# A four-block hybrid layer in eight chunks: the steps of each engine in another order

### What is the reference?

```python
def reference(x, ...):                       # x: (1, 2048, 256)
    x = x + attn_a(layernorm(x))             # retention, 16 heads, with its own SwiGLU (682 hidden)
    x = x + ffn(layernorm(x))                # gate/up/down with integer weights, 704 hidden
    x = x + attn_b(layernorm(x))             # selective scan, 16 states per feature
    x = x + ffn(layernorm(x))                # the same feed-forward again
    return x

def attn_a(x):
    h = layernorm(x) * n1w + n1b
    scores = (q @ k.T) * decay               # causal decay mask per head, no softmax
    ret = group_norm(scores @ v)
    x = x + (silu(h @ wg) * ret) @ wo
    h2 = layernorm(x) * n2w + n2b
    return x + (silu(h2 @ w1) * (h2 @ w2)) @ w3

def ffn(x):
    W = (wq - 128.0) * scale[:, None]        # integers 0..31 less 128, for gate, up and down
    return (silu(x @ Wg.T) * (x @ Wu.T)) @ Wd.T

def attn_b(x):
    delta = softplus((x @ xp_dt.T) @ dt.T + dtb)
    # h_t = exp(delta_t * A) * h_{t-1} + delta_t * u_t * B_t ;  y_t = sum_n h_t * C_t + u_t * D
```

### What does the change do?

Each engine gets the same operations with the same waits and buffers, in another order. The cut between steps is moved as well: TensorE's step now begins in the middle of f1 (gate_up 3) and no longer at f2's first down, so many pieces carry an index that is one chunk further back, although they stand at the same place in the stream. `pe_step` therefore runs for one step more, and the point from which TensorE uses the flag lies earlier in the stream: f1 of chunk 1 from gate_up 3 on and f2 of chunk 1 now stand behind it.

Below are the parts in which the order itself differs most; the other engines' lists are laid out anew in the same manner.

```diff
         def pe_step(pe, i, low):
+            pe_gate_up(pe, i - 2, f1, 3, True)
+            pe_down(pe, i - 2, f1, 0)
...
+            pe_gate_up(pe, i - 2, f2, 0, low)
...
+            pe_gate_up(pe, i - 2, f2, 5, low)
+            pe_values_turn(pe, i - 1)
+            pe_collect(pe, i - 3, 3)
             pe_down(pe, i - 2, f2, 0)
             pe_down(pe, i - 2, f2, 1)
-            pe_collect(pe, i - 3, 4)
             pe_down(pe, i - 2, f2, 2)
             pe_down(pe, i - 2, f2, 3)
             pe_down(pe, i - 2, f2, 4)
             pe_down(pe, i - 2, f2, 5)
             pe_ret_turn(pe, i - 1)
+            pe_collect(pe, i - 3, 4)
+            pe_collect(pe, i - 3, 5)
             pe_project(pe, i - 1)
             pe_norm_turn(pe, i - 2, n4)
-            pe_collect(pe, i - 3, 5)
             pe_norm_turn(pe, i - 1, n2)
             pe_state_inputs(pe, i - 2)
             pe_collect(pe, i - 3, 6)
+            pe_gate_up(pe, i - 1, f1, 0, True)
             pe_norm_turn(pe, i, n1)
-            pe_gate_up(pe, i - 1, f1, 0, True)
             pe_steps_size(pe, i - 2)
             pe_gate_up(pe, i - 1, f1, 1, True)
...
-            pe_gate_up(pe, i - 1, f2, 0, low)
...
         def dve_step(dve, i):
...
             dve_gate(dve, i - 2, f1, 0)
             dve_up(dve, i - 2, f1, 0)
-            dve_carry(dve, i - 2, 1)
+            if i == 2:
+                dve_wide(dve, 1)
             dve_steps_size(dve, i - 3)
             dve_scan_back(dve, i - 4)
+            dve_norm_stats(dve, i - 4, n5)
             dve_gate(dve, i - 2, f1, 1)
-            dve_norm_stats(dve, i - 4, n5)
+            if i == 2:
+                dve_wide_spread(dve)
             dve_up(dve, i - 2, f1, 1)
...
             dve_gate(dve, i - 2, f1, 4)
-            if i == 2:
-                dve_wide_spread(dve)
...
         def pool_step(pool, i):
+            pool_norm_split(pool, i - 2, n2)
+            pool_collect(pool, i - 4, 7)
+            pool_norm_split(pool, i - 1, n1)
+            pool_norm_stats(pool, i - 4, n5)
+            pool_residual(pool, i - 2)
+            pool_drive(pool, i - 3, 0)
+            pool_drive(pool, i - 3, 1)
+            pool_drive(pool, i - 3, 2)
+            if i == 2:
+                pool_wide_spread(pool)
+            pool_collect(pool, i - 3, 0)
+            pool_collect(pool, i - 3, 1)
+            pool_norm_stats(pool, i - 2, n3)
...
-            pool_norm_stats(pool, i - 3, n5)
-            pool_drive(pool, i - 2, 0)
-            pool_drive(pool, i - 2, 1)
-            if i == 1:
-                pool_wide_spread(pool)
-            pool_residual(pool, i - 1)
-            pool_collect(pool, i - 2, 0)
...
                 with pe.If(wide > 0):
-                    for i in range(3, CHUNKS + 3):
+                    for i in range(3, CHUNKS + 4):
                         pe_step(pe, i, True)
                 with pe.Else():
-                    for i in range(3, CHUNKS + 3):
+                    for i in range(3, CHUNKS + 4):
                         pe_step(pe, i, False)
```

More of the change, by code:

```diff
@@ L1082, in pe_step @@
         def pe_step(pe, i, low):
+            pe_gate_up(pe, i - 2, f1, 3, True)
+            pe_down(pe, i - 2, f1, 0)
+            pe_norm_turn(pe, i - 4, n5)
+            pe_keys(pe, i - 1)
+            pe_gate_up(pe, i - 2, f1, 4, True)
+            pe_down(pe, i - 2, f1, 1)
+            pe_gate_up(pe, i - 2, f1, 5, True)
+            pe_keys_values(pe, i - 1, 0)
+            pe_down(pe, i - 2, f1, 2)
+            pe_scan_skip(pe, i - 3)
+            pe_gate_up(pe, i - 4, f3, 0, low)
+            pe_down(pe, i - 2, f1, 3)
+            pe_gate_up(pe, i - 4, f3, 1, low)
+            pe_down(pe, i - 2, f1, 4)
+            pe_down(pe, i - 2, f1, 5)
+            pe_collect(pe, i - 3, 0)
+            pe_keys_values(pe, i - 1, 1)
+            pe_gate_up(pe, i - 4, f3, 2, low)
+            pe_gates(pe, i - 1)
+            pe_outer(pe, i - 1)
+            pe_gate_up(pe, i - 4, f3, 3, low)
+            pe_scores(pe, i - 1, 0, 0)
+            pe_gate_up(pe, i - 4, f3, 4, low)
+            pe_norm_turn(pe, i - 2, n3)
+            pe_collect(pe, i - 3, 1)
+            pe_gate_up(pe, i - 4, f3, 5, low)
+            pe_scores(pe, i - 1, 0, 1)
+            pe_states(pe, i - 1)
+            pe_down(pe, i - 4, f3, 0)
+            pe_gate_up(pe, i - 2, f2, 0, low)
+            pe_collect(pe, i - 3, 2)
+            pe_down(pe, i - 4, f3, 1)
+            pe_gate_up(pe, i - 2, f2, 1, low)
+            pe_scores(pe, i - 1, 1, 0)
+            pe_values(pe, i - 1, 0)
+            pe_down(pe, i - 4, f3, 2)
+            pe_gate_up(pe, i - 2, f2, 2, low)
+            pe_scores(pe, i - 1, 1, 1)
+            pe_down(pe, i - 4, f3, 3)
+            pe_down(pe, i - 4, f3, 4)
+            pe_gate_up(pe, i - 2, f2, 3, low)
+            pe_down(pe, i - 4, f3, 5)
+            pe_gate_up(pe, i - 2, f2, 4, low)
+            pe_values(pe, i - 1, 1)
+            pe_gate_up(pe, i - 2, f2, 5, low)
+            pe_values_turn(pe, i - 1)
+            pe_collect(pe, i - 3, 3)
             pe_down(pe, i - 2, f2, 0)
             pe_down(pe, i - 2, f2, 1)
-            pe_collect(pe, i - 3, 4)
             pe_down(pe, i - 2, f2, 2)
@@ L1101, in pe_step @@
             pe_collect(pe, i - 3, 7)
+            pe_gate_up(pe, i - 1, f1, 2, True)
             pe_queries(pe, i)
[L1103 to L1132, removed]
-            pe_gate_up(pe, i - 1, f2, 0, low)
[L1134 to L1150, removed]
         def act_first(act):
@@ L1160, in act_step @@
         def act_step(act, i):
[L1161 to L1168, removed]
-            if i == 1:
-                act_weights(act, 5)
-            if i == 1:
-                act_weights(act, 6)
+            act_norm_turn(act, i - 2, n3)
+            act_decay(act, i - 3, 7)
+            act_gate_up(act, i - 4, f3, 5)
+            act_gate_up(act, i - 2, f2, 0)
+            act_decay(act, i - 3, 8)
+            act_gate_up(act, i - 2, f2, 1)
+            act_decay(act, i - 3, 9)
+            act_gate_up(act, i - 2, f2, 2)
+            act_decay(act, i - 3, 10)
+            act_gate_up(act, i - 2, f2, 3)
+            act_decay(act, i - 3, 11)
             if i == 1:
                 act_weights(act, 7)
[L1175 to L1190, removed]
             act_gate_up(act, i - 2, f2, 4)
-            act_decay(act, i - 3, 12)
             act_values(act, i - 1)
@@ L1195, in act_step @@
             act_group_norm(act, i - 1)
+            act_norm_twice(act, i - 1)
+            act_decay(act, i - 3, 12)
+            act_ret_turn(act, i - 1)
+            act_norm_apply(act, i - 2, n4)
             act_decay(act, i - 3, 13)
-            act_ret_turn(act, i - 1)
-            act_decay(act, i - 3, 14)
-            act_norm_apply(act, i - 2, n4)
             act_norm_turn(act, i - 2, n4)
@@ L1202, in act_step @@
             act_norm_apply(act, i - 1, n2)
-            act_decay(act, i - 3, 15)
+            act_decay(act, i - 3, 14)
             act_norm_turn(act, i - 1, n2)
             act_norm_round(act, i - 1, n2)
+            act_decay(act, i - 3, 15)
             act_norm_apply(act, i, n1)
@@ L1208, in act_step @@
             act_state_inputs(act, i - 2)
+            act_gate_up(act, i - 1, f1, 0)
             act_norm_turn(act, i, n1)
+            act_steps_size(act, i - 2)
             act_norm_round(act, i, n1)
-            act_gate_up(act, i - 1, f1, 0)
-            act_steps_size(act, i - 2)
             act_steps_exp(act, i - 2)
-            if i == 1:
-                act_weights(act, 8)
             act_gate_up(act, i - 1, f1, 1)
@@ L1223, in act_step @@
             act_norm_turn(act, i - 3, n5)
-            act_keys(act, i)
             act_gate_up(act, i - 1, f1, 4)
             act_decay(act, i - 2, 1)
+            act_keys(act, i)
             act_gate_up(act, i - 1, f1, 5)
             act_decay(act, i - 2, 2)
+            act_keys_values(act, i, 0)
             act_gate_up(act, i - 3, f3, 0)
+            act_decay(act, i - 2, 3)
+            act_gate_up(act, i - 3, f3, 1)
+            act_decay(act, i - 2, 4)
+            act_gate_up(act, i - 3, f3, 2)
+            act_keys_values(act, i, 1)
+            act_gates(act, i)
+            act_decay(act, i - 2, 5)
+            act_norm_apply(act, i - 1, n3)
+            if i == 1:
+                act_weights(act, 8)
+            act_gate_up(act, i - 3, f3, 3)
+            if i == 0:
+                act_weights(act, 5)
+            if i == 0:
+                act_weights(act, 6)
+            act_decay(act, i - 2, 6)
+            act_gate_up(act, i - 3, f3, 4)
         def dve_first(dve):
@@ L1233, in dve_first @@
             dve_prepare(dve, 1)
+            dve_clear(dve)
             dve_weights(dve, 0)
-            dve_clear(dve)
             dve_tables(dve)
@@ L1241, in dve_step @@
         def dve_step(dve, i):
+            dve_scan(dve, i - 4, 7)
+            dve_score(dve, i - 2, 2)
+            dve_gate(dve, i - 5, f3, 5)
```

(189 more changed lines are left out.)

### Where does the old version spend its time?

How to read it: one execution, slowest core, us unless ns; L and a number is a source line. 1 busy time by engine, 2 the same in 40 slices (tenths; PEclk the granted TensorE clock), 3 DMA queues, 4 the chain that set the end, 5 groups by cost and what they waited for, 6 DMA issues and landing times.

```text
span 738.6 us, 12077 instructions
## 1 busy us (share of the span) xinstructions
PE 603.6 (82%) x4416; PEld 540.2 (73%) x4416; DVE 549.7 (74%) x1169; ACT 351.1 (48%) x723; POOL 407.5 (55%) x358
## 2 busy tenths in 40 slices
PE   0663988899699989998799979996999788956637
PEld 0542977798588968897689869985998678845526
DVE  4565657499669996899789967997799759846633
ACT  3322312755176437653755456554755355435311
POOL 0111030388466765775668565765677468847940
PEclk9965979899899997999999969999999789976858
DMA  8500000221022122212031203210311131222100
GB/s 317 189 1 0 2 0 1 88 72 59 17 88 72 30 72 88 59 44 72 22 110 58 72 9 109 72 48 10 117 53 44 35 109 59 79 63 96 54 32 16
DMA packets 26925, 46.85 MB, mean 63 GB/s; under 512 B 2800, under 2 KB 9456, under 8 KB 26736
## 3 DMA queue, kind: packets, MB, share of 16 engines
q1 hardware_dynamic: 26864, 46.05, 19.2%
HBM read 43.68 MB, written 2.36 MB: 62 GB/s over the span
## 4 chain that ended last, share of the span: by engine, by line
PE 53%; DVE 23%; ACT 8%; issue 8%; POOL 6%; DMA 2%; SPq 1%; POOLq 0%; DVEq 0%; ACTq 0%
PE bank L304 27%; PE bank L356 10%; DVE hbuf L961 5%; PE bank L522 5%; PE bank L423 4%; PE bank L322 3%; DVE hid L782 2%; DVE n_stats L730 2%; POOL n_rstd L990 2%; PE bank L450 2%; DVE hid L788 1%; ACT gated L758 1%; DVE ret_rstd L902 1%; DMA raw_w<-w_dram 1%; ACT bank L660 1%
## 5 line engine op out<-in xcount | busy, mean ns | idle before, releaser
L961 DVE TENSOR_TENSOR_SCAN hbuf<-bank,hstate,hbuf 128x256 f32<-128x256 f32 x256 | 177.6, 736 | 34.7 <-ACT bank L660 29.1
L1017 POOL TENSOR_TENSOR hbuf<-du,b_rep 128x1024 f32<-128x1024 f32 x64 | 151.6, 2375 | 60.7 <-PE bank L522 43.6
L660 ACT ACTIVATE bank<-delta,a_neg 128x256 f32<-128x256 f32 x256 | 111.8, 470 | 98.3 <-DVE hbuf L961 98.1
L1029 POOL TENSOR_TENSOR hbuf<-hbuf,c_rep 128x1024 f32<-128x1024 f32 x64 | 152.1, 2376 | 5.2
L304 PE MATMUL bank<-in_f_hi,gu_hi 128*128 128x256 f32 x384 | 113.7, 322 | 9.6 <-DVE hid L788 4.8
L990 POOL TENSOR_TENSOR n_rstd<-n_var,cst 128x2 f32<-128x2 f32 (+1 forms) x40 | 30.5, 763 | 134.5 <-DVE n_var L735 100.1
L304 PE MATMUL bank<-in_f_lo,gu_hi 128*128 128x256 f32 x384 | 101.5, 291 | 0.0
L782 DVE SCALAR_TENSOR_TENSOR hid<-hid,bank 128x256 f32<-128x256 f32 x144 | 59.1, 411 | 54.5 <-ACT hid L580 54.0
L356 PE MATMUL bank<-dn_int,hid 128*128 128x256 f32 x384 | 95.2, 389 | 3.3 <-issue 3.3
L304 PEld LDWEIGHTS bank<-in_f_hi,gu_hi 128*128 128x128 f32 x384 | 76.3, 199 | 17.2 <-DVE hid L788 7.2
L522 PE MATMUL bank<-cst,hbuf 128*128 128x128 f32 x512 | 77.9, 303 | 13.3 <-POOL hbuf L1029 13.3
(11 more groups left out here) (161 smaller groups left out, 1325.7 us busy)
## 6 DMA issues: line engine op xcount, KB each, us to landing
c_rep<-bc_dram SPq DMA_DIRECT2D x64, 256.0 KB, 3.4
b_rep<-bc_dram SPq DMA_DIRECT2D x64, 256.0 KB, 3.8
xr<-x_dram SPq DMA_DIRECT2D x8, 256.0 KB, 5.3
out_dram<-xr SPq DMA_DIRECT2D x8, 256.0 KB, 2.2
raw_w<-w_dram SPq DMA_DIRECT2D x2, 768.0 KB, 10.1
raw_gu<-w_gu_dram SPq DMA_DIRECT2D x2, 768.0 KB, 12.0
raw_qkvg<-w_qkvg_dram SPq DMA_DIRECT2D x2, 512.0 KB, 5.9
cst<-consts_dram SPq DMA_DIRECT2D x1, 1024.0 KB, 8.3
```

Source lines behind the costliest of these rows:

```text
L660: nc.scalar.activation(banks[6][:, ft * T:(ft + 1) * T], delta[:, c % 2, ft, :], ACT.Exp, scale=a_neg[:, k:k + 1]).then_inc(decay_made, 1)
L961: nc.vector.tensor_tensor_scan(h, banks[6][:, ft * T:(ft + 1) * T], h, hstate[:, n, ft:ft + 1], ALU.mult, ALU.add).then_inc(scanned, 1)
L1017: nc.gpsimd.tensor_tensor(hbuf[:, g % 3], du[:].unsqueeze(1).to_broadcast([P, 2, FT, T]), b_rep[:, g % RING].unsqueeze(2).to_broadcast([P, ...
L1029: nc.gpsimd.tensor_tensor(h, h, c_rep[:, g % RING].unsqueeze(2).to_broadcast([P, 2, FT, T]), ALU.mult).then_inc(outs_made, 1)
```

### How long did it take before?

| | before |
|---|---|
| time, median of 3 | 740.38 us (739.88 to 742.38) |
| profiled execution | 740.38 us, its span 738.6 us |
| TensorE matmuls busy | 603.6 us (82%) |
| VectorE busy | 549.7 us (74%) |
| GpSimd busy | 407.5 us (55%) |
| ScalarE busy | 351.1 us (48%) |
| TensorE busy from 200 to 270 us / 550 to 620 us | 66.0 of 70 us / 62.1 of 70 us |
| TensorE busy from 50 to 100 us / 680 to 738 us | 34.1 of 50 us / 35.1 of 58 us |
| transposes that sum up the scan (L522, 64 collects of 8) | 77.9 us |

### What happened to the run time?

The kernel now needs 4.7% more time.

The kernel became slower: 774.94 us (774.5 to 776.33, 4 runs) against 740.23 us, a ratio of 1.0466 with a 95% interval of 1.0442 to 1.049. That is 34.7 us more.

What follows compares the result with a forecast made beforehand. The prediction took TensorE to bound the middle of the run, busy over 90% from 200 to 620 us. Its sum was 740.4 - 3.7 - 5 - 2 = 729.7 us, so 730 us, range 715 to 744.

Steps and rivals of the forecast that it cites:

- The steady part gains 2 us: Steady part: two collects fill the in_attn_lo wait, 10.5 us in all; most returns as waiting for gated; 2 us counted.
- The operations keep their durations: Whole kernel, unstated in the prediction: its sum has no term for operations getting longer or shorter.
- The residual add ahead of the all-reduce gives 3.7 us: Head, chunk 0: residual add goes before the flag's all-reduce, so VectorE's 3.7 us wait for it comes back.
- Half of the low-part products are gone, worth 5 us: Step 3, f2 of chunk 1: if the flag is zero, 24 products of 0.283 us go, 6.8 us, 5 counted.
- Nothing changes in the tail: Tail: no gain counted, since its scan alternates between VectorE and GpSimd as before.
- The strongest way to slower, 751 us: N2 gap and other engines' orders cost 1.2 us each per chunk, 19 us against 8.7 gained: 751 us; slower: 0.17.

### Why was the prediction wrong?

The forecast was 730 us, a gain of 10 us; the kernel took 774.9 us, 34.7 us more than before.

**Main cause.** In each steady chunk VectorE's short group-norm operations, which read two tensors from SBUF or work on SBUF alone, stood still behind two GpSimd operations of 2.35 us instead of one, on the way to TensorE's next turn. With the root's values in PSUM and every engine's order left as the change made it, the kernel took 738.8 us instead of 774.9 us, and each of the root's Newton operations took at most 197 ns while GpSimd worked beside it. The same edit on the old order brought 723.5 us instead of 739.4 us. So the stalls cost 36 us in the new order and 16 us in the old: 20 of the 34.7 us lost. The other 15 us (738.8 against 723.5 us) are the new order without those stalls. Up to the projection of chunk 2 it is 3.4 us behind, in the five chunks from there to chunk 7 it takes 76.4 us each against 73.2 us, and the tail is 4 us shorter. In one such chunk TensorE waits 6.7 us against 4.3 us and is busy 70.2 us against 68.9 us, at a mean granted clock of 0.96 against 0.98. Which line of the new order makes it was not isolated and stays open; moving TensorE's collect 5 back to its old place, with the root in PSUM, changed the time by only 1.1 us.

**What the stalls cost beyond their own length.** From the end of its sum of squares to the scaling of the gated retention, the group norm took 7.5 us in a chunk with two stalls and 3.3 us without: 4.2 us. But a steady chunk of the new order took 81.9 us on average with the stalls and 76.4 us with the root in PSUM, 5.5 us less: TensorE was busy 72.0 us in the one, at a mean granted clock of 0.92 to 0.94, and 69.7 us in the other, at 0.96 to 0.98. The old order shows the same, 76.5 and 73.2 us a chunk, with TensorE busy 70.2 us (0.92 to 0.97) and 68.1 us (0.98 to 1.00). In the execution where only collect 5 was moved back, two chunks with equal waits of TensorE differed by 2.1 us, its busy time by 2.0 us, at 0.92 and 0.96. So the stalls cost more than a wait: some 2 us of the difference in a chunk is TensorE doing the same work at a lower clock.

**Step by step.**

- *The steady part gains 2 us, because two collects fill the wait for the split retention output and most of that comes back in the gap before n2's turn.* The exchange was seen rightly and its sign was wrong: the one wait fell from 1.8 us to nothing, the other rose from 0.3 to 3.7 us in a steady chunk. With collect 5 alone back in its old place the kernel took 765.4 us instead of 774.9 us; with the root in PSUM the same move brought only 1.1 us (738.8 to 737.7 us). So this exchange is not the main cause.
- *The operations keep their durations.* This was assumed without being said, and it is the step that failed. The sum priced waits and matmuls by rows and took the other engines' new order to cost nothing. The runs showed 20 us in its place for VectorE's stalls behind GpSimd, and 15 us for the rest of the new order. The sign of the stalls was on the old trace: one operation of the root, L902, had a mean of 460 ns although most of its instructions took 0.19 us, and the chain that ended last had such a piece of over 2 us in each of chunks 3 to 7.
- *The residual add ahead of the all-reduce gives 3.7 us.* The add did come 7.9 us earlier, at 86.3 instead of 94.2 us. The stretch from chunk 0's projection sum to the sum that ends its first feed-forward stayed as long, 31.3 against 30.7 us, because the downs on TensorE ended only then: VectorE waited 3.0 us for them instead of 3.7 us for GpSimd. The wait of one engine changed its releaser. Meanwhile a stall of 3.3 us in chunk 0's group norm helped to put its projection 4.7 us later.
- *Half of the low-part products are gone, worth 5 us.* They are gone, 24 of 48, but the term was mis-sized: it added up lengths of 0.283 us to 6.8 us, while matmuls overlap and the next one starts some 0.12 us after each, so 24 of them are worth about 3 us of TensorE. Even these did not come back: without the group-norm stalls the stretch from chunk 1's projection to chunk 2's took 73.6 us in the new order and 71.5 us in the old one. TensorE was busy for 61.5 and 62.3 us of them, so it waited longer.
- *Nothing changes in the tail.* From chunk 7's projection sum to the end the changed kernel took 151.3 us, the kernel before 153.7 us: 2.4 us gained that were not counted.
- *The strongest way to slower, 751 us.* It named the gap before n2's turn and new costs of the other engines, at a collect's 1.2 us each. The direction was right; the size was not, since it priced no wait that a GpSimd operation could put on VectorE.

**Why these operations meet.** In the new order two releases let GpSimd's drive begin at the group norm: ScalarE's normed copy stands behind the group norm's squares, and GpSimd, which needs it, stood 6.55 us for it and then ran a drive and a collect right into VectorE's root. With that copy put back, GpSimd's drive waited 4.1 us for the collect that TensorE now does just ahead of f2's downs, and began at the same place. Its executions took 752.7 to 765.0 us, and the root still stalled twice per chunk. Putting that copy and collect 5 back gave 759.5 us. One release moved is not enough where the next one lies at the same point.

The Trainium skill, "SBUF — State Buffer", section "Who interferes with whom", says that a VectorE instruction with two SBUF inputs contends with a GpSimd instruction that reads SBUF, and that the one that comes second waits for the whole of the first. The trace agrees for the two-input operations on which the stalls fell: L902, one operation of the root, stood from 363.54 to 365.81 us, and GpSimd's drive ended at 365.77 us. That sentence does not cover the stalls of 1.67 and 2.31 us in the changed kernel's chunk 7, which fell on two other operations of the root (L887 and L893) that read one tensor from SBUF and write to SBUF.

### What carries over to other kernels?

Before a reordering is priced, look for groups whose mean duration is far above what most of their instructions take: here such operations had a hidden partner on another engine, and the new order changed how often they met. On VectorE keep short operations of a latency chain from reading two SBUF tensors while GpSimd works; a PSUM operand was enough here, and made the old order 2% faster too. A wait filled or a hold removed is only worth something if nothing else ends at the same point, so ask of each saving what releases the engine next.

### What did the runs show of the hardware?

- VectorE operations with two SBUF inputs (scalar_tensor_tensor), and tensor_scalar from SBUF to SBUF, waited for a GpSimd operation's end, up to 3.29 and 2.57 us, instead of taking 0.18 to 0.19 us. Operations with one of their inputs in PSUM did not: the gate of hid, which reads a PSUM bank, took 411 ns in the mean of 144 in both kernels and never over 423 ns, and the root's 72 operations took at most 197 ns with one input in PSUM.
- Not every recorded overlap with GpSimd held them. In the changed kernel, while GpSimd's power operation on 4 numbers per partition was recorded from 361.80 to 362.81 us, a scalar_tensor_tensor with two SBUF inputs began at 362.57 us and took 0.19 us.
- TensorE's clock fell after it had stood. In the changed kernel it was busy for 0.39 of the 4 us from 366.36 to 370.36 us, in which it waited for the gated retention, and from 370.36 to 374.36 us, where it turned that retention and did two collects, the granted clock was 0.50 (1.2 GHz); the mean of that chunk was 0.94. With the root in PSUM, order unchanged, the steady chunks had 0.96 to 0.98. The fall is not tied to every such wait: with ScalarE's copy and collect 5 both back, TensorE waited 3.3 us for the gated retention and the mean of three chunks was 0.98.
